# A new order for the first three turns of a four-layer transformer kernel, with loads as words of their own and seven small groups of unread products

### Which function is being tuned?

```python
mod = jax.nn.silu(t_emb) @ adaln_w + adaln_b          # (16, 256) @ (256, 1536)
sh_sa, sc_sa, g_sa, sh_ff, sc_ff, g_ff = jnp.split(mod[:, None, :], 6, axis=-1)
xm = _ln(x) * (1.0 + sc_sa) + sh_sa
q, k, v = heads(xm @ qkv_w + qkv_b)                   # 16 heads of 16
x = x + g_sa * (_attend(q, k, v) @ sa_proj_w + sa_proj_b)
q = _heads(_ln(x) @ q_w + q_b)
k, v = heads(context @ kv_w + kv_b)                   # 120 context rows
x = x + _attend(q, k, v) @ ca_proj_w + ca_proj_b
xm = _ln(x) * (1.0 + sc_ff) + sh_ff
h = jax.nn.gelu(xm @ fc1_w + fc1_b, approximate=True)
x = x + g_ff * (h @ fc2_w + fc2_b)
```

### What does the change do?

Loads become words of their own: `Z.ZL` keeps the load of the condition and of the bias rows, the modulation weights and gate biases move to a new word `Z.ZA`, and `W0.load` is divided into `W0.raw`, `W0.v`, `W0.proj`, `W0.v2`, `W0.cp`, `W0.cpb`, `W0.fc1` and `W0.fc2`; `W1.load` is named `W1.l1`. `START` has a new order. Seven places in it, `Z0.warm` to `Z6.warm`, take the next ring buffer and multiply the 128x128 identity by itself four times; nothing reads the product. `TURN`, `WITH_L1` and `TAIL` have words in new places; each holds the words that it held. The diff, with the lists of `TAIL` left out:

```diff
--- before.py
+++ after.py
@@ -47,79 +47,99 @@
 
 
 TURN = """
-F.S0 E.RES f.O1 f.PV3 E.H0
-F.S1 P.V E.H1 P.V.d
+F.S0 f.O1 f.PV3 E.H0
+F.S1 P.V E.RES E.H1 P.V.d
 F.S2 P.LN E.H2
-F.S3 A.PR p.N E.H3 F.X P.gld A.PR.d
+F.S3 E.H3 p.N P.gld A.PR F.X A.PR.d
 G.S0 F.M B.PR B.PR.d R.C
-G.S1 E.F20a E.F20b R.N G.X
-F.T0 G.M R.A P.Q R.RES e.N
-F.T1 E.F20b.d P.K c.NC e.A P.Q.d F.PV0 P.K.d
-G.T0 P.ST p.A F.O0 e.LN R.LN F.PV1 G.O0
-G.T1 G.PV0 c.AC
-P.ld P.RES R.KV G.O1 R.KV.d E.F21a
+G.S1 E.F20a E.F20b G.X
+F.T0 E.F20b.d R.N P.Q e.N G.M R.A
+F.T1 e.A p.A P.Q.d P.K F.PV0
+G.T0 c.NC P.RES F.PV1 P.K.d
+P.ld R.LN e.LN F.O0 R.RES G.O0
+G.T1 E.gld c.AC P.ST R.KV R.KV.d E.F21a G.O1 G.PV0
 F.T2 R.Q G.PV1
-F.T3 c.ld E.gld E.F21b R.Q.d E.F21b.d F.PV2
+F.T3 E.F21b E.F21b.d F.PV2 R.Q.d c.ld
 """.split()
 WITH_L1 = """
 F.S0 f.PV3 E.H0
 F.S1 1R.C P.V P.V.d P.LN
-F.S2 P.gld E.H1 E.H2 f.O1
+F.S2 P.gld E.H1 f.O1 E.H2
 F.S3 F.X 1R.LN E.RES E.H3
 1G.S0 A.PR F.M A.PR.d
-1G.S1 B.PR 1G.X E.F20a
-G.S0 1G.M B.PR.d E.F20b
-G.S1 1R.RES E.F21a
-1G.T0 E.F20b.d P.Q
-1G.T1 R.N e.N P.Q.d P.K G.X e.A 1G.O0 P.K.d 1G.PV0
+1G.S1 1G.X B.PR E.F20a
+G.S0 E.F20b 1G.M B.PR.d
+G.S1 E.F21a
+1G.T0 1R.RES E.F20b.d P.Q e.N
+1G.T1 R.N e.A P.Q.d 1G.PV0 R.RES G.X 1G.O0 P.K
 F.T0 E.F21b 1G.PV1
-F.T1 G.M R.A
-P.ld 1R.Q F.PV0 E.F21b.d
-G.T0 F.PV1 1G.O1 p.N p.A 1R.Q.d 1R.KV R.RES
-G.T1 R.LN R.C F.O0 G.PV0 1R.KV.d E.gld G.O0 1B.PR 1p.N
-F.T2 1p.NC G.PV1 R.Q 1B.PR.d
-F.T3 R.KV G.O1 1R.ld R.Q.d F.PV2 1p.A 1p.AC R.KV.d e.LN c.ld P.ST P.RES
+F.T1 G.M F.PV0 P.K.d R.A
+P.ld 1R.Q E.F21b.d
+G.T0 F.PV1 1G.O1 R.C p.N p.A 1R.KV 1R.Q.d F.O0
+G.T1 G.PV0 1R.KV.d G.O0 R.LN 1B.PR 1p.N 1p.NC
+F.T2 G.PV1 G.O1 R.Q E.gld R.Q.d P.RES
+F.T3 R.KV P.ST 1p.AC 1R.ld 1B.PR.d F.PV2 c.ld 1p.A R.KV.d e.LN
 """.split()
 
 START = """
-P0.ld Z0.ZL P0.N P0.A P1.ld W0.load Z0.ZT Z0.ZC P0.LN Z0.ZM0 Z0.ZM1 Z0.ZM2 Z0.ZM3 W0.self P0.Q P0.Q.d P0.K
-P0.K.d P1.N P1.A Z0.ZG0 Z0.ZG1 Z0.ZS0 Z0.ZS1 Z1.ZL P2.ld R0.ld F0.S0 Z1.ZC Z1.ZM0 Z1.ZM1 Z1.ZM2 Z1.ZM3 Z2.ZL
-W0.cross F0.S1 P0.V P0.V.d F0.S2 P1.LN F0.S3 Z2.ZC Z2.ZM0 Z2.ZM1 Z2.ZM2 Z2.ZM3 Z2.ZG0 Z2.ZG1 Z2.ZS0 Z2.ZS1
-Z3.ZL F0.X P0.gld F0.M F0.T0 P1.Q P1.Q.d F0.T1 P0.RES F0.PV0 P1.K P1.K.d F0.PV1 F0.O0 P2.N P2.A R0.NC F0.T2
-R0.AC F0.T3 F0.PV2 P3.ld R1.ld F1.S0 Z3.ZC Z3.ZM0 Z3.ZM1 Z3.ZM2 Z3.ZM3 Z3.ZG0 Z3.ZG1 Z3.ZS0 Z3.ZS1 W1.load
-F0.PV3 F0.O1 F1.S1 P1.V P1.V.d F1.S2 P2.LN F1.S3 F1.X A0.PR A0.PR.d P1.gld F1.M R0.C R0.N F1.T0 P2.Q P2.Q.d
-R0.A R0.RES F1.T1 P1.RES F1.PV0 P2.K P2.K.d F1.PV1 F1.O0 R0.LN P3.N P3.A R1.NC F1.T2 R0.Q R0.Q.d R1.AC F1.T3
-F1.PV2 R0.KV R0.KV.d P4.ld R2.ld F2.S0 F1.PV3 F1.O1 F2.S1 P2.V P2.V.d F2.S2 P3.LN F2.S3 F2.X A1.PR A1.PR.d
-P2.gld G0.S0 F2.M R1.C G0.S1 G0.X R1.N F2.T0 G0.M P3.Q P3.Q.d R1.A R1.RES F2.T1 P2.RES F2.PV0 P3.K P3.K.d
-G0.T0 F2.PV1 F2.O0 R1.LN P4.N G0.T1 G0.PV0 G0.O0 P4.A R2.NC F2.T2 G0.PV1 G0.O1 R1.Q R1.Q.d R2.AC F2.T3 F2.PV2
-R1.KV R1.KV.d P5.ld R3.ld
+W0.v Z0.ZT Z0.ZC Z0.warm P1.ld P0.N P0.A Z0.ZM0 Z0.ZM1 P0.ld Z0.ZL Z0.ZA Z1.ZL W0.raw Z0.ZG0
+W0.fc1 Z0.ZS0 W0.self P0.LN P0.Q P0.K P0.Q.d P0.K.d Z1.ZC Z1.ZA P1.N Z0.ZM3 Z0.ZG1 Z0.ZM2 P3.ld W0.fc2
+F0.S0 Z2.ZL P1.A Z2.ZA Z1.warm Z1.ZM0
+F0.S1 Z1.ZM2 Z1.ZM3 Z0.ZS1 Z3.ZL Z1.ZM1 Z2.warm
+F0.S2 P0.V Z2.ZS0 Z2.ZC P0.V.d P1.LN
+F0.S3 W0.cross Z2.ZM0 Z2.ZG0 P2.ld F0.X Z2.ZM1 Z2.ZM2 Z2.ZM3 Z2.ZG1 F0.M
+F0.T0 P1.Q Z2.ZS1 Z3.ZA
+F0.T1 P1.Q.d Z3.ZC P2.N F0.PV0 W0.proj
+F0.T2 P1.K R0.ld F0.PV1 P1.K.d F0.O0 Z3.ZM1 Z3.warm Z3.ZS0 F0.PV2 Z3.ZM0
+F0.T3 Z4.warm W0.cpb Z3.ZG0 Z3.ZM2 F0.PV3 R1.ld P4.ld F0.O1 Z5.warm W0.v2
+F1.S0 Z3.ZG1 P1.V W0.cp P2.A P0.gld P0.RES R0.C
+F1.S1 P1.V.d Z3.ZM3
+F1.S2 Z6.warm
+F1.S3 A0.PR A0.PR.d Z3.ZS1 P2.LN F1.M F1.X P1.gld R0.N
+F1.T0 P2.Q
+F1.T1 R0.A P2.K P2.Q.d R0.RES R0.LN P1.RES F1.PV0
+F1.T2 P2.K.d P2.V
+F1.T3 P2.V.d P3.N F1.PV1 P3.A R0.KV F1.O0
+F2.S0 R0.Q R0.KV.d R0.Q.d
+F2.S1 F1.PV2 P3.LN F1.PV3
+F2.S2 F1.O1 W1.l1
+F2.S3 A1.PR
+G0.S0 F2.X
+G0.S1 F2.M R1.C
+F2.T0 P2.gld A1.PR.d R1.N P3.Q R1.A P4.N
+F2.T1 P2.RES P3.K R1.LN F2.PV0 G0.M G0.X R1.RES
+G0.T0 P3.Q.d P3.K.d F2.PV1 G0.PV0
+G0.T1 F2.O0 R1.Q P5.ld
+F2.T2 G0.O0 R2.ld R1.KV
+F2.T3 R1.KV.d G0.PV1 P4.A F2.PV2 G0.O1 R3.ld R1.Q.d
 """.split()
 TAIL = """
...
 """.split()
 
 AHEAD = {"P": 1, "p": 2, "F": 0, "f": -1, "A": -1, "R": -1, "c": 0, "G": -2, "B": -3, "e": -3, "E": -4,
@@ -134,7 +154,7 @@
 ROLE = {"p": "P", "f": "F", "c": "R", "e": "E", "1p": "R", "1R": "R", "1G": "G", "1B": "B"}
 
 RING_STEPS = ("LN", "C", "Q", "K", "V", "KV", "M", "PR", "H0", "H1", "H2", "H3", "F20a", "F21a",
-              "ZT", "ZC", "ZM0", "ZM1", "ZM2", "ZM3", "ZG0", "ZG1")
+              "ZT", "ZC", "ZM0", "ZM1", "ZM2", "ZM3", "ZG0", "ZG1", "warm")
 
 
 def turn(i, nb):
@@ -591,7 +611,7 @@
             def load_fc2(m):
                 weight(w_fc2[:, :, :], w(m, "fc2_w"), w_fc2_loaded, MC)
 
-            def load_tables(m):
+            def load_rows(m):
                 if m == 0:
                     sp.dma_start(cond, a["cond_1024"][0:nb, :]).then_inc(cond_loaded, 16)
                 else:
@@ -599,6 +619,8 @@
                 for at, v in row_vectors(m):
                     sp.dma_start(rows[at:at + v.shape[0] // P, :], v.rearrange("(n p) -> n p", p=P))\
                         .then_inc(rows_loaded, 16)
+
+            def load_modulation(m):
                 if m > 0:
                     sp.wait_ge(mods_psum, 4 * m)
                     sp.wait_ge(gates_psum, 2 * FULL_BEFORE[m])
@@ -641,34 +663,32 @@
                 elif step in ("K", "KV"):
                     lay_k(attends[r], m, n)
                 if step == "ZL":
-                    load_tables(m)
+                    load_rows(m)
+                elif step == "ZA":
+                    load_modulation(m)
                 elif step in ("ZS0", "ZS1"):
                     g = int(step[2])
                     sp.wait_ge(gate_times_bias, 2 * FULL_BEFORE[m] + g + 1)
                     sp.dma_start(gate_rows[m][:, 2 * g:2 * g + 2, :], gate_sb[0:nb, 2 * g:2 * g + 2, :])\
                         .then_inc(gate_stored, 16)
-                elif r == "W" and step != "load":
+                elif r == "W" and step in ("self", "cross"):
                     at = orderings.index((m, step)) + 1
                     if at < len(orderings):
                         sp.wait_ge(w_ordered, 2 * at)
                         load_raw(*orderings[at])
                 elif r == "W":
-                    if m == 1:
+                    if step == "l1":
                         sp.wait_ge(mods_psum, 4 * LAYERS)
                         sp.wait_ge(gates_psum, 2 * len(FULL_LAYERS))
                         weight(w1_v, w(1, "kv_w")[:, D:2 * D], w1_loaded)
                         weight(w1_cp, w(1, "cp_w"), w1_loaded)
                         spread(vc_bias[False], w(1, "kv_b")[D:2 * D], b1_loaded)
                         spread(cp_bias[False], w(1, "cp_b"), b1_loaded)
-                        continue
-                    load_raw(*orderings[0])
-                    load_v(0)
-                    load_proj(0)
-                    load_v2(0)
-                    load_cp(0)
-                    load_cp_bias(0)
-                    load_fc1(0)
-                    load_fc2(0)
+                    elif step == "raw":
+                        load_raw(*orderings[0])
+                    else:
+                        {"v": load_v, "proj": load_proj, "v2": load_v2, "cp": load_cp, "cpb": load_cp_bias,
+                         "fc1": load_fc1, "fc2": load_fc2}[step](0)
                 elif r == "P" and step == "ld" and m == 0:
                     if n >= 2:
                         sp.wait_ge(x_loaded.sem(m, n - 2), x_loaded.after(m, n - 2))
@@ -826,7 +846,7 @@
             for r, m, step, n, here in steps_d:
                 xs = [x[n][:, t, :] for t in range(TT)]
                 ctx_in = [context[context_loaded.buffer(m, n)][0:S, :]] if step in ("NC", "AC") else None
-                if r == "W" and step != "load":
+                if r == "W" and step in ("self", "cross"):
                     at = orderings.index((m, step)) + 1
                     dve.wait_ge(w_raw_loaded, 32 * at)
                     into = (w_qk,) * 2 if step == "self" else cross_weights(m)[0:2]
@@ -1170,6 +1190,11 @@
                             last = mm(ps[:, nb * j:nb * (j + 1)], w_ada[:, k, at:at + P], silu_t[:, k, :],
                                       start=k == 0, stop=k == KC - 1)
                     last.then_inc(mods_psum, 1)
+                elif step == "warm":
+
+                    pe.wait_ge(ident_ready, 1)
+                    for _ in range(4):
+                        mm(ps[:, 0:P], ident[:, :], ident[:, :], start=True, stop=True)
                 elif step in ("ZG0", "ZG1"):
                     pe.wait_ge(ada_loaded, ada_done(m))
                     if m == 0:
```

More of the change, by code:

```diff
@@ L96 @@
+G0.T1 F2.O0 R1.Q P5.ld
+F2.T2 G0.O0 R2.ld R1.KV
+F2.T3 R1.KV.d G0.PV1 P4.A F2.PV2 G0.O1 R3.ld R1.Q.d
 """.split()
 TAIL = """
[L98 to L102, removed]
-G13.S0 B12.PR B12.PR.d
[L104 to L119, removed]
@@ L120 @@
```

(29 more changed lines are left out.)

### What did one profiled run look like?

One profiled execution on the slowest core, in us unless ns is written; L12 is line 12 of the kernel. 1 busy time (PEld: TensorE's weight loads), 2 busy tenths in 40 slices (PEclk: granted clock), 3 DMA queues, 4 the chain that ended last, 5 costly groups with the idle time before them and its releaser, 6 DMA issues.

```text
span 2601.0 us, 66311 instructions
## 1 busy us (share of the span) xinstructions
PE 2504.6 (96%) x27522; PEld 1872.3 (72%) x27522; DVE 1859.6 (71%) x3543; ACT 1271.5 (49%) x1810; POOL 462.8 (18%) x510
## 2 busy tenths in 40 slices
PE   5878999999999999999999999999999999999998
PEld 5556777777777777777677777777777777777777
DVE  4466787777777777777776776777767777677653
ACT  0334555555445555555445455455454544545443
POOL 0101221111211112111112121121211212112121
PEclk7789999999999999999999999999999999999999
DMA  5222322222222223232212212222123221222201
GB/s 186 98 86 65 98 85 82 75 73 73 77 73 69 88 82 96 81 109 71 65 59 75 73 58 81 70 90 85 59 95 94 80 81 59 80 85 80 79 31 45
DMA packets 236749, 207.56 MB, mean 80 GB/s; under 512 B 87682, under 2 KB 222020, under 8 KB 236452
## 3 DMA queue, kind: packets, MB, share of 16 engines
q1 hardware_dynamic: 236452, 203.32, 25.0%
HBM read 58.34 MB, written 4.39 MB: 24 GB/s over the span
## 4 chain that ended last, share of the span: by engine, by line
PE 84%; DVE 11%; ACT 2%; issue 2%; DMA 0%; POOL 0%; SPq 0%; DVEq 0%; POOLq 0%; ACTq 0%
PE o_acc L1297 12%; PE ring L1205 10%; PE ring L1328 10%; PE score L1244 10%; PE ring L1319 10%; PE score L1266 8%; PE ring L1309 7%; DVE row_max_F L937 5%; DVE row_max_G L937 5%; PE ring L1101 4%; PE ring L1213 3%; PE score L1271 3%; PE ring L1225 3%; ACT probs L1074 2%; PE ring L1228 2%
## 5 line engine op out<-in xcount | busy, mean ns | idle before, releaser
L1074 ACT ACTIVATE probs<-score 120x2048 f32<-120x2048 f32 (+1 forms) x320 | 601.7, 1880 | 443.2 <-PE score L1271 438.7
L937 DVE TENSOR_REDUCE row_max_F<-score 128x8 f32<-128x2048 f32 x192 | 438.7, 2285 | 114.7 <-PE score L1244 114.5
L1328 PE MATMUL ring<-w_fc,h_t 128*128 128x256 f32 x1536 | 367.7, 386 | 1.0 <-ACT h_t L1085 1.0
L1319 PE MATMUL ring<-x_t_E,w_fc 128*128 128x256 f32 x1536 | 365.8, 384 | 0.5 <-DVE v_self L911 0.5
L937 DVE TENSOR_REDUCE row_max_G<-score 128x16 f32<-128x1920 f32 x128 | 276.1, 2157 | 118.5 <-PE score L1244 118.5
L1085 ACT ACTIVATE h_t<-ring,cols 128x256 f32<-128x256 f32 x384 | 161.0, 472 | 379.7 <-PE ring L1319 379.7
L959 DVE STREAM_TRANSPOSE o_turned<-o_acc 128x512 f32<-128x512 f32 x224 | 159.5, 712 | 246.3 <-PE o_acc L1297 243.0
L1319 PEld LDWEIGHTS ring<-x_t_E,w_fc 128*128 128x128 f32 x1536 | 282.9, 190 | 57.1 <-issue 19.1
L1328 PEld LDWEIGHTS ring<-w_fc,h_t 128*128 128x128 f32 x1536 | 282.5, 190 | 45.7 <-ACT h_t L1085 1.4
L766 POOL TENSOR_TENSOR x<-x,gated 128x256 f32<-128x256 f32 x96 | 70.5, 734 | 762.5 <-DVE gated L991 762.3
L1297 PE MATMUL o_acc<-probs,v_self 128*17 128x256 f32 x3072 | 204.7, 383 | 0.0
(11 more groups left out here) (134 smaller groups left out, 3857.9 us busy)
## 6 DMA issues: line engine op xcount, KB each, us to landing
q_G<-q_parts SPq DMA_DIRECT2D x256, 128.0 KB, 2.2
q_F<-q_parts SPq DMA_DIRECT2D x192, 128.0 KB, 2.1
k_F<-k_parts SPq DMA_DIRECT2D x96, 256.0 KB, 2.5
k_F<-k_parts SPq DMA_DIRECT2D x192, 128.0 KB, 2.2
k_G<-k_parts SPq DMA_DIRECT2D x128, 120.0 KB, 2.2
k_G<-k_parts SPq DMA_DIRECT2D x256, 60.0 KB, 1.9
gate_now_P<-gate_rows SPq DMA_DIRECT2D x48, 256.0 KB, 3.2
gate_now_E<-gate_rows SPq DMA_DIRECT2D x48, 256.0 KB, 3.4
```

The lines of the kernel that those rows point to most:

```text
L937: nc.vector.tensor_reduce(dst, src, AX.X, ALU.max).then_inc(row_max_ready[r].sem, 1)
L1074: nc.scalar.activation(probs[v % 2][0:keys, :, :], score[0:keys, :].rearrange("p (h q) -> p h q", h=2 * GROUPS), ACT.Exp, scale=SCALE).the ...
L1319: last = mm(ps[:, c % 2 * NT:(c % 2 + 1) * NT], w_fc1[:, k, c * P:(c + 1) * P], buffer(x_t, r, m, n)[:, k, :], start=k == 0, stop=k == KC - 1)
L1328: last = mm(ps[:, 0:D], h_t[:, k, t * P:(t + 1) * P], w_fc2[:, k, :], start=k == 0, stop=k == MC - 1)
```

### How long did it take before?

| what | value |
|---|---|
| median of three runs | 2602.89 us (2601.8 to 2603.39) |
| the profiled execution: its time, its span | 2602.94 us, 2601.0 us |
| PE busy | 2504.6 us, 96% of the span |
| DVE busy | 1859.6 us, 71% |
| ACT busy | 1271.5 us, 49% |
| POOL busy | 462.8 us, 18% |
| chain that ended last | PE 84%, DVE 11%, ACT 2%, issue 2% |

### What was expected?

The prediction took the steady part to be bound by TensorE and put the gain in the start: 10 us for the order, 8 us for gaps and 18 us after 75 us, 36 us in all, for 2567 us, between 2545 and 2592 us.

### Faster or slower?

The edit hardly moved the run time (-0.28%).

The changed kernel took 2594.35 us in the median of 9 runs (2592.03 to 2598.12), the kernel before 2602.12 us beside it (2599.74 to 2605.89). The ratio is 0.9972, with a 95% interval of 0.9961 to 0.9982: 7.8 us or 0.3% faster, where 2567 us had been forecast. The profiled execution took 2594.35 us, its span is 2592.4 us.

The account below looks back on a forecast made before the run.

Parts of the forecast that it names:

- The first step: Steady part: bound by TensorE, so the new orders of turns and tail give or take 0 to 5 us.
- The second step: Start: layer 1's wait and products, 11.7 us, no longer stand ahead of the first scores; 10 us gained from the order.
- The third step: From 25 to 75 us: half of TensorE's gaps, about 16.3 us of idle time, are filled; 8 us gained.
- The fourth step: Stages after 75 us: gaps and clock give 18 us, as much as the order and the earlier gaps together.
- The fifth step: Seven groups of unread products: a few microseconds where they fall on work, nothing in a gap; counted as even.

### Why was the prediction wrong?

The prediction had the sign and the place of the gain right and its size wrong by a factor of more than four: 36 us forecast, 7.8 us measured, 2594.35 us outside a range that ended at 2592.

**The main cause.** The kernel gets faster because the modulation and gate products of layers 1 to 3 are made a word at a time in places where TensorE waited, and no longer in three blocks between score words. With that alone changed in the kernel before (and layer 1's weight load moved behind the last table, for which it waits), it took 2591.84 us, 12.3 us less than the kernel before (ratio 0.9955, 0.9938 to 0.9971). With that alone taken out of the changed kernel (and without unread products in either) the time rose from 2592.07 to 2613.79 us. The gain shows best at one spot: from sample 1's first row maximum to its second it was 16.90 us before, and is 3.65 us now. Before, TensorE made layer 3's tables there, 10 us long, after a wait of 2.59 us for the biases' columns, and the vector engine had no scores to work on. Another 4.2 us of the 16.90 are sample 0's last products with the values, which the changed kernel makes ahead of that spot; where they stay and the tables alone are spread, the distance is 4.83 us. The block was also made at a granted clock of 0.50, after idle time: 32 rows took 7.01 us that take 3.90 us at 1.00. Waits weigh more than clock: with the tables alone spread, TensorE's idle time up to the steady part fell by 8.2 us and its busy time by 4.1 us. Nor is layer 3's block by itself the price: put back alone, it met the full clock and the kernel took 1.5 us more than the changed one. How the rest divides over the blocks of layers 1 and 2 and the clock that they leave behind wasn't tried.

**From 12 to 8 us.** The new tail gives back 3.3 us: with the old tail in the changed kernel it took 2591.09 us, and the stretch from the last self-attention maximum to the end was 126.5 us for 131.0. Of the 4.5 us, 3.1 are seen where the clock doesn't drop in that stretch (129.6 us with the new list, 126.5 us with the old), and 1.4 are such a drop in the profiled execution of the changed kernel. Three waits account for 2.0 us of the 3.1; the rest stays open. The unread products cost some 2 us: without them 2592.07 us. The interval of that run overlaps the changed kernel's, but twelve products a place, at 2599.30 us, lie on the same line.

**Step by step.** The first step said that the steady part is bound by TensorE and that the new turns and tail move the time by at most 5 us either way. That held: the steady part is 2232.89 us long for 2233.61, and 2234.87 us with the new turns and the old tail. The tail's 3.3 us are inside the 5, but nothing for it went into the sum.

The second step took 10 us from the order, because layer 1's products were thought to stand ahead of the first scores, at 47.74 us. This is the step that failed first, and it was a misreading of the chain of waits: those were sample 0's second scores. Its first begin at 34.56 us before and 33.99 us after, as the list of words says. The wait for layer 1's weights and its block stood between the first and the second, and dividing the block brought the second row maximum forward by 6.6 us (48.96 to 42.33 us) but the fourth by 1.3 us (56.77 to 55.46 us), since the parts that were moved stand between the later ones. So the 10 us weren't there to be had in that form; they were to be had only once, together with the next step's.

The third step took 8 us from gaps filled between 25 and 75 us. That held in its place and size: 9.9 us of idle time went (16.3 to 6.4), and sample 0's first T products begin 7.4 us sooner (64.94 for 72.32 us). But it was added to the 10 us of the second step as a gain of its own, and there is only one. The lead is spent at once on four of the six parts of layer 3's tables, three groups of unread products and sample 0's last products with the values, which now stand ahead of sample 1's scores (its first row maximum comes 1.2 us sooner, 87.98 for 89.16 us), and is paid back behind them, where layer 3's block was (the second one comes 14.4 us sooner). At the entry of the steady part 12.1 us are left of the 36.

The fourth step set "as much as both together", 18 us, for the stretch after 75 us. The 13.2 us by which sample 1's first two row maxima have moved together lie there, but they are the lead of the stage before, cashed. From sample 1's last row maximum to the steady part it takes 118.1 us for 116.3 before: that stretch holds no table in either kernel, and from 175 to 200 us idle 6.7 of 25 us at a clock of 0.86 became idle 8.4 us at 0.85. The term was read from a gap, with no word named that would move into it or out of it. What holds that stretch wasn't tried; the timeline has TensorE waiting there for row maxima, probabilities and laid keys.

The fifth step counted the unread products as even. They cost about 2 us (medians; the intervals overlap). The clock answers to many of them: time at half clock in the start was 58.0 us with twelve in each place. With four it was 71.7 us, and 68.3 us in another kernel with the same start, for 75.1 us with none, and that is too little to tell from chance. The theory that they make the gain falls, since the gain is there whole in a kernel that has none. Where a block stays they may matter more: with layer 3's tables back in one piece and four products a place, the block met full clock and the kernel took 2595.82 us. Whether the products or the other spread tables kept the clock up there wasn't tried.

The Trainium skill, "TensorE: Matmul & The Clock Gate", Part 1, tells of two states of the array's clock, 1.2 and 2.4 GHz, set by how busy the engine has been recently. The trace agrees: its records hold 0.50 and 1.00 and nothing else, and the block after idle time is at 0.50. The same page, under "HAM oscillation", advises, for products with few rows, restructuring the loop so that the engine doesn't wait after each short piece of work. In this kernel short pieces were put into the waits instead: with the tables alone spread, TensorE's busy time in the start fell by 4.1 us, beside 8.2 us of idle time.

**The rest of the new order in the start.** Norms, projections and divided loads in their new places are worth 0.9 us at most in the start once the tables are spread: the kernel before with the tables spread is in the steady part at 216.79 us, the changed kernel without products at 215.89 us. With the tables in blocks they cost 5.8 us (234.94 for 229.11 us).

### What carries over to other kernels?

Work that isn't tied to a place (tables, weights in another order) should go a word at a time into the waits between dependent steps, and not as a block between two steps that another engine is waiting for. What that saves is at most the length of the block on that chain, at the clock that the block met, with the wait ahead of it: a 5.8 us block at full clock cost 1.5 us here when it was put back alone. To size such a change, name for each moved word the step that no longer waits for it, and compare the kernels at the same step and not at the same microsecond: a gap filled is a gain only where the moved work has left the chain. Unread products that raise the clock are worth a try alone, never inside a larger change, since they cost 2 us here that the order's 12 us hid.

### What was not expected of the hardware?

The granted clock can be bought with unread work, though it didn't pay here. Twelve products a place for four are 56 more and kept TensorE busy 15.9 us longer in the start; time at half clock there fell by 13.7 us, and the kernel took only 5.0 us more. And the same list can meet another clock when only what ran ahead of it differs: the new tail took 131.0 us with one stretch at half clock, from 2517.1 to 2520.6 us, in the changed kernel, and 129.6 us without one where the unread products are left out.
